# Self-attention on one Trainium2 core: the weighing turned round, and the output projection moved one tile behind

**Profiler page.** How to read it: one execution, slowest core, us unless ns; L and a number is a source line. 1 busy time by engine, 2 the same in 40 slices (tenths; PEclk the granted TensorE clock), 3 DMA queues, 4 the chain that set the end, 5 groups by cost and what they waited for, 6 DMA issues and landing times.

```text
span 888.3 us, 18400 instructions
## 1 busy us (share of the span) xinstructions
PE 842.9 (95%) x5206; PEld 558.1 (63%) x5207; DVE 492.2 (55%) x1262; ACT 378.5 (43%) x761; POOL 268.7 (30%) x491
## 2 busy tenths in 40 slices
PE   4999999979999999999899999999999999999995
PEld 2677666654444444444677777777777777777664
DVE  2566666666888888886785333333333333257663
ACT  1333333346666666667324223333333333322221
POOL 9334333320111111111327776000000000277771
PEclk9999999979999999999999999999999999999998
DMA  8665667942243231420002223133333333233331
GB/s 209 134 168 147 157 170 160 239 98 50 56 91 80 65 96 49 97 50 4 1 1 101 101 97 110 60 99 107 103 107 105 106 106 106 78 98 106 102 110 36
DMA packets 94482, 88.00 MB, mean 99 GB/s; under 512 B 12700, under 2 KB 83052, under 8 KB 94444
## 3 DMA queue, kind: packets, MB, share of 16 engines
q1 hardware_dynamic: 67648, 51.26, 23.6%
q10 hardware_dynamic: 20460, 18.95, 7.3%
q0 software_dynamic: 6336, 17.31, 6.1%
HBM read 51.04 MB, written 36.04 MB: 98 GB/s over the span
## 4 chain that ended last, share of the span: by engine, by line
PE 79%; POOL 6%; DVE 4%; issue 4%; ACT 3%; DMA 2%; SPq 1%; POOLq 0%; DVEq 0%; ACTq 0%
PE bank L1117 11%; PE bank L1040 10%; PE bank L1132 8%; PE bank L875 8%; PE bank L863 7%; PE bank L832 6%; POOL back L667 4%; PE bank L1057 4%; PE bank L715 3%; PE bank L762 2%; PE bank L1111 2%; PE bank L1124 2%; ACT arena L1276 2%; PE bank L1059 2%; PE bank L885 2%
## 5 line engine op out<-in xcount | busy, mean ns | idle before, releaser
L1479 DVE TENSOR_REDUCE nmax<-bank 128x2 f32<-128x512 f32 x256 | 164.8, 685 | 42.6 <-PE bank L832 40.4
L1040 PE MATMUL bank<-w13T,aT_all 128*128 128x352 f32 x448 | 151.3, 460 | 0.0
L667 POOL DMA_INDIRECT back<-y_rows,slot_i x66 | 66.9, 1014 | 222.0 <-DMA y_rows<-yg 203.2
L1276 ACT ACTIVATE arena<-bank 128x1024 f32<-128x1024 f32 x128 | 126.7, 1015 | 8.7 <-PE bank L863 8.6
L1117 PE MATMUL bank<-w13T,xgT 128*128 x324 | 109.5, 460 | 0.1
L1318 ACT ACTIVATE dsilu<-bank 128x176 f32<-128x176 f32 x112 | 35.6, 318 | 145.5 <-PE bank L1040 145.4
L1040 PEld LDWEIGHTS bank<-w13T,aT_all 128*128 128x128 f32 x448 | 79.3, 190 | 26.3
L832 PE MATMUL bank<-ks,qs 128*128 128x256 bf16 x512 | 80.7, 278 | 5.5 <-DVE nmax L1479 5.5
L1132 PE MATMUL bank<-w2T,hidT 128*128 x324 | 83.3, 380 | 0.9 <-ACT hidT L1357 0.6
L875 PE MATMUL bank<-arena,vs 128*32 128x256 f32 x1024 | 77.9, 389 | 0.2
L1753 DVE TENSOR_TENSOR hid<-bank,silu 128x176 f32<-128x176 f32 x81 | 27.7, 342 | 90.4 <-ACT silu L1353 90.4
(11 more groups left out here) (182 smaller groups left out, 1267.5 us busy)
## 6 DMA issues: line engine op xcount, KB each, us to landing
xg<-spare SPq DMA_DIRECT2D x81, 128.0 KB, 2.3
y_rows<-yg ACTq DMA_DIRECT2D x81, 128.0 KB, 2.3
spare<-w2T SPq DMA_DIRECT2D x64, 128.0 KB, 2.3
qs<-spare SPq DMA_DIRECT2D x32, 256.0 KB, 4.2
spare<-w2T SPq DMA_DIRECT2D x64, 96.0 KB, 3.9
ks<-spare SPq DMA_DIRECT2D x32, 192.0 KB, 3.3
aT_all<-in_L_ffn_w ACTq DMA_DIRECT2D x16, 352.0 KB
w2T<-in_ctx SPq DMA_DIRECT2D x32, 64.0 KB, 3.3
```

The costliest lines, as they stand in the source:

```text
L667: pool.indirect_dma_start(out=back[t % 3][:, k, :], out_offset=None, in_=y_rows[:, :], in_offset=bass.IndirectOffsetOnAxis(ap=slot_i[:, n: ...
L1040: mm = pe.matmul(bUp[n % 3], aT_all[:, t, c, :], w13T[:, 2 * m + h, c, :], start=(c == 0), stop=(c == DC - 1))
L1276: act.activation(prob2[:, k, :, :, :].rearrange("p c h q -> p (c h q)"), sT[k % 2][:, :], ACT.Exp, scale=SCALE).then_inc(s_ex, 1)
L1479: dve.tensor_reduce(nmax2[b][:, :, h % 2, h // 2], sS[h % 2][:, :].rearrange("p (c f) -> p c f", c=DC), AX.X, ALU.max, negate=True).then_i ...
```

**Old kernel.**

| what | before |
|---|---|
| median of three runs | 890.82 us (888.82 to 891.48) |
| the profiled execution, its time | 890.36 us |
| its span in the trace | 888.3 us |
| TensorE busy over the span | 842.9 us (95%) |
| VectorE, ScalarE busy | 492.2 us, 378.5 us |
| TensorE busy from 100 to 150 us | 48.60 of 50 us |
| VectorE busy from 100 to 150 us | 31.45 of 50 us |

**Reference program.**

```python
q, k, v = x @ Wq, x @ Wk, x @ Wv                 # (32, 64, 256) each
scores = einsum('bes,bfs->bef', qT, kT) / sqrt(8)    # (32, 256, 256)
weights = softmax(scores, axis=-1)
attn = swapaxes(einsum('bef,bfs->bes', weights, vT), 1, 2)
x = layernorm(x + attn @ Wo)
```

**Patch.**

- `weigh` takes the values as the stationary side and the exponentials as the moving one; sequence 0 writes columns 0 to 63 of the array's output and sequence 1 columns 64 to 127. The softmax sums come from a matmul with a block of ones, on all 64 rows of a half.
- `attention` takes the reciprocal of all sums (128 x 256) and multiplies into `attn`; two TensorE transposes (`turn_attn`) and a ScalarE copy (`copy_attn`) make `attnT` of it.
- `turn_attn` and `project_out` of a tile run in the next step, the projection to values ahead of the one to q and k. The norm runs one step later, and `split_x` two.
- The turned maxima go to another bank, and the order of the SyncE loads and of the work around the last tile is changed.

```diff
-        v_aug = [early(f"v_aug{p}", [P, DC, NB, S + 1]) for p in range(2)]
+        v_in = [early(f"v_in{p}", [P, DC, NB, S]) for p in range(2)]
+        ones_s = early("ones_s", [P, S])
+        attn = w2T[:, 22]
...
             sp.wait_ge(s_zero, 9)
+            load2(0, 0)
             for p in range(2):
-                load2(p, p)
                 step(T - 4 + p, p, True)
-            load2(2, 2)
+            load2(1, 1)
             for p in range(2):
                 step(T - 2 + p, p, False)
+            load2(2, 2)
...
             def weigh(t, p):
 
                 pe.wait_ge(s_p1, t + 1)
-                for e in range(DC):
+                if not isinstance(t, int) or t > 0:
+                    pe.wait_ge(s_aT, t)
+                for f in range(DC):
                     for b in range(NB):
-                        n = e * NB + b
-                        for f in range(DC):
-                            mm = pe.matmul(b7[:, n * (S + 1):(n + 1) * (S + 1)], prob1[:, b, f, e * P:(e + 1) * P],
-                                           v_aug[p][:, f, b, :], start=(f == 0), stop=(f == DC - 1))
+                        pe.matmul(b7[b * S:(b + 1) * S, D:2 * D], ones_s[:, :], prob1[:, b, f, :], start=(f == 0),
+                                  stop=(f == DC - 1))
+                for f in range(DC):
+                    for b in range(NB):
+                        mm = pe.matmul(b7[b * S:(b + 1) * S, 0:D], v_in[p][:, f, b, :], prob1[:, b, f, :], start=(f == 0),
+                                       stop=(f == DC - 1))
                 mm.then_inc(s_pv, 1)
 
+            def turn_attn(t):
+                pe.wait_ge(s_at, 2 * t + 2)
+                for c in range(DC):
+                    mm = pe.transpose(b7[:, c * P:(c + 1) * P], attn[:, c * P:(c + 1) * P], ident[:, :])
+                mm.then_inc(s_aTp, 1)
+
...
-            def step(t, p, more, i):
-
+            def step(t, p, i):
+
+                begun = not isinstance(t, int) or t > 0
+                project_v(t + 1)
+                if begun:
+                    turn_attn(t - 1)
                 turn_max(t)
-                project(t + 1, 1 - p)
+                project_qk(t + 1)
+                if begun:
+                    project_out(t - 1, b2[:, D:2 * D])
                 scores_T(t, p)
                 scores(t + 1, 1 - p)
                 turn_w13(t, p, 0, i + 1)
                 weigh(t, p)
-                if not isinstance(t, int):
+                if not isinstance(t, int) or t < T - 2:
                     front(t + 2, p, i + 1)
                 turn_w13(t, p, 1, i + 1)
-                project_out(t, b2[:, D:2 * D])
...
-                sums = b7[:, 0:DC * NB * (S + 1)].rearrange("p (n s) -> p n s", s=S + 1)
-                att.link(dve, dve.reciprocal(rec1[:, :], sums[:, :, S]))
-                att.did(dve.tensor_tensor(attnT[:, :, :, :].rearrange("p c b s -> p (c b) s"), sums[:, :, 0:S],
-                                          rec1[:, :].unsqueeze(2).to_broadcast([P, DC * NB, S]), ALU.mult))
+                att.link(dve, dve.reciprocal(rec1[:, :], b7[:, D:2 * D]))
+                if not isinstance(t, int) or t > 0:
+                    dve.wait_ge(s_aTp, t)
+                att.did(dve.tensor_tensor(attn[:, :], b7[:, 0:D], rec1[:, :], ALU.mult))
...
-            def step(t, p, more, i):
+            def step(t, p, i):
+                copy_v(t + 1, 1 - p)
+                if not isinstance(t, int) or t > 1:
+                    split_x(t - 2)
+                if not isinstance(t, int) or t > 0:
+                    norm1_sums(t - 1, b2[:, D:2 * D])
+                    norm1_scale(t - 1)
                 maxima(t + 1)
                 attention(t)
                 cut_maxima()
-                norm1_sums(t, b2[:, D:2 * D])
-                norm1_scale(t)
-                if not isinstance(t, int):
-                    copy_v(t + 2, p)
-                split_x(t)
```

More of the change, by code:

```diff
@@ L167, in layer @@
         prob1 = aT_all[:, 8:8 + NB * DC].rearrange("p (b f) c n -> p b f (c n)", b=NB)
-        rec1 = early("rec1", [P, DC * NB])
+        rec1 = w2T[:, 23]
         attnT = w2T[:, 9].rearrange("p (c b s) -> p c b s", c=DC, b=NB)
@@ L265, in layer @@
         s_at = sem("s_at")
+        s_aTp = sem("s_aTp")
+        s_aT = sem("s_aT")
         s_op = sem("s_op")
@@ L378, in tiles2, with tiles_late @@
             step(T - 2, 0, True, T // 2 - 1)
+        def tiles_late(eng, step):
+            for t in range(2):
+                step(t, t, 0)
+            with eng.Fori(1, T // 2 - 1) as i:
+                for p in range(2):
+                    step(2 * i + p, p, i)
+            step(T - 2, 0, T // 2 - 1)
         def tiles3(eng, step):
@@ L568, in _ @@
             con.did(pool.iota(row_i[:, :], pattern=[[0, 1]], base=0, channel_multiplier=1))
-            for p in range(2):
-                con.did(pool.memset(v_aug[p][:, :, :, S:S + 1], 1.0))
+            con.did(pool.memset(ones_s[:, :], 1.0))
             for c in range(DC):
@@ L707, in front, with project_qk @@
                 mm.then_inc(s_xTp, 1)
-            def project(t, p):
+            def project_qk(t):
                 pe.wait_ge(s_xT, t + 1)
@@ L716, in project, with project_v @@
                 mm.then_inc(s_qkp, 1)
-                if not isinstance(t, int) or t > 0:
-                    pe.wait_ge(s_ln, 3 * t - 2)
+            def project_v(t):
+                pe.wait_ge(s_xT, t + 1)
+                if not isinstance(t, int) or t > 2:
+                    pe.wait_ge(s_ln, 3 * t - 5)
                 for f in range(DC):
@@ L737, in turn_max @@
                 pe.wait_ge(s_np, 5 * t + 5)
+                if isinstance(t, int) and t == 0:
+                    pe.wait_ge(s_xT, 2)
                 for n in range(NB * DC):
-                    mm = pe.transpose(b7b[0:NPART, n * P:(n + 1) * P], nparts[:, n, :], identb[:, :])
+                    mm = pe.transpose(b0[:, :].bitcast(BF16)[0:NPART, 2 * D + n * P:2 * D + (n + 1) * P], nparts[:, n, :],
+                                      identb[:, :])
                 mm.then_inc(s_nTp, 1)
@@ L757, in weigh @@
                 pe.wait_ge(s_p1, t + 1)
-                for e in range(DC):
+                if not isinstance(t, int) or t > 0:
+                    pe.wait_ge(s_aT, t)
+                for f in range(DC):
                     for b in range(NB):
-                        n = e * NB + b
-                        for f in range(DC):
-                            mm = pe.matmul(b7[:, n * (S + 1):(n + 1) * (S + 1)], prob1[:, b, f, e * P:(e + 1) * P],
-                                           v_aug[p][:, f, b, :], start=(f == 0), stop=(f == DC - 1))
-                mm.then_inc(s_pv, 1)
-            def project_out(t, to):
-                pe.wait_ge(s_at, 2 * t + 2)
+                        pe.matmul(b7[b * S:(b + 1) * S, D:2 * D], ones_s[:, :], prob1[:, b, f, :], start=(f == 0),
[4 more added lines that the diff above has]
+                                       stop=(f == DC - 1))
+                mm.then_inc(s_pv, 1)
+            def turn_attn(t):
[3 more added lines that the diff above has]
+                mm.then_inc(s_aTp, 1)
+            def project_out(t, to):
+                pe.wait_ge(s_aT, t + 1)
+                if isinstance(t, int) and t == T - 1:
+                    pe.wait_ge(s_p1, T)
+                else:
+                    pe.wait_ge(s_v, min(t + 3, T) if isinstance(t, int) else t + 3)
                 for c in range(DC):
@@ L812, in step @@
                 weigh(t, p)
-                if not isinstance(t, int):
+                if not isinstance(t, int) or t < T - 2:
                     front(t + 2, p, i + 1)
                 turn_w13(t, p, 1, i + 1)
-                project_out(t, b2[:, D:2 * D])
             front(0, 0, 0)
             pe.wait_ge(s_w, 48)
-            project(0, 0)
+            project_qk(0)
+            project_v(0)
             scores(0, 0)
@@ L823, in _ @@
             pe.wait_ge(s_wo, 16)
-            tiles2(pe, step)
+            tiles_late(pe, step)
             sS = (b1, b2)
@@ L963, in first_scores @@
                 head_scores(n // H, 0, n // H, n % H, 0)
+            turn_attn(T - 2)
             turn_max(T - 1)
@@ L967, in _ @@
             turn_late(1)
+            project_out(T - 2, b2[:, D:2 * D])
             scores_T(T - 1, 1)
             pe.wait_ge(s_wT, DC * (T - 1) + 1)
-            pe.wait_ge(s_ln, 3 * (T - 1) + 1)
             loaded2(0, 0)
             first_scores(0)
-            first_scores(1)
             pe.wait_ge(s_w2, 16 * 6 * DC)
             turn_late(2)
+            pe.wait_ge(s_ln, 3 * (T - 1) + 1)
+            first_scores(1)
+            weigh(T - 1, 1)
             turn_late(3)
-            weigh(T - 1, 1)
-            turn_late(4)
             first_scores(2)
             first_scores(3)
+            turn_late(4)
+            turn_attn(T - 1)
+            first_scores(4)
             project_out(T - 1, b56[:, D:2 * D])
```

(38 more changed lines are left out.)

**After the run.** Slower: a run takes 4.1% more time than it did.

The changed kernel takes 927.54 us (median of four runs, 921.68 to 928.42) where the kernel before takes 890.4: 1.0414 times, with an interval of 1.0383 to 1.0445. That is some 37 us slower, and 3.5 us above the top of the predicted range.

What follows compares the result with a forecast made beforehand. TensorE was taken to set the pace, except where each step hangs on VectorE from weighing to turned maxima. 19 us over 15 steps plus 2 at the last tile gave 912 us, 8 in 10 between 899 and 924.

Steps and rivals of the forecast that it cites:

- The reciprocal grows by its elements, to about 1.6 us.: VectorE's reciprocal between weighing and turned maxima: 256 elements a partition instead of 4, 5.5 ns each more, 1.4 us longer.
- the line through the two short ones: Reciprocal timings used for the estimate: 182 ns for four elements, 248 ns for sixteen, so 5.5 ns for each more.
- TensorE's own work hardly changes.: Self-attention step: weighing stays about 1.86 us, two added transposes some 0.2 us, both projections near 0.9 us only change places.
- the sum: Predicted step length: weighing-to-turned-maxima stretch from 1.76 to about 3.2 us, rest of the step 0.1 to 0.2 us shorter.
- A step goes to about 11.05 us, 19 us over 15 steps.: Each self-attention step grows from 9.78 us as the VectorE stretch lengthens and TensorE has little to fill it.
- 0 to 5 us more at the last tile, 2 in the likeliest case.: End of self-attention: split rows come two tiles later, their stores hold back the queue, one load is moved away.
- the forecast wait: TensorE's existing 4.39 us wait for VectorE at the last tile, where 0 to 5 us more was put.
- Nothing behind the self-attention.: The prediction put no added time on anything after the self-attention's last tile.

**Why the prediction was wrong.**

The main cause of the measured outcome is the reciprocal of 128x256 sums, 1.76 us where that of 128x4 took 0.18, in the chain from the weighing to the turned maxima on which TensorE waits. With it cut back to four elements a partition the changed kernel took 900.39 us instead of 927.54; put alone into the kernel before, it made 927.26 us out of 890. A second part of the loss needs the first: behind the long reciprocal VectorE's small cuts of the maxima fall on GpSimd's operations, and with these made short the changed kernel took 911.78 us.

The direction and the main mechanism were forecast, and the time was not. Point by point:

- *The reciprocal grows by its elements, to about 1.6 us.* It took 1.757 or 1.758 us in every one of 16 uses, 0.16 more than forecast (the line through the two short ones gives 1.57). Right within a tenth.
- *TensorE's own work hardly changes.* Nearly right. The weighing on two column halves takes 1.88 us (from its start at 108.53 us to the next work at 110.41) where 1.86 were counted; measured in the same way it took 1.81 before (116.50 to 118.31). With a short reciprocal a step is 10.17 us against 9.78, so the rest of the change costs 0.4 us there, while the sum had taken 0.1 to 0.2 off for it; a wait of 0.24 us for ScalarE's copy ahead of the projection to values is in it.
- *A step goes to about 11.05 us, 19 us over 15 steps.* This is the step that failed, for want of a term for what the longer chain meets. The first full step took 11.04 us, and in a run in which GpSimd cut only 8 of the context's 256 columns all steps behind the first took 11.03 to 11.07. Two small misses cancel in that: from the reciprocal to the turned maxima it was put at about 3.2 us and took 2.96, and the rest of the step was put 0.1 to 0.2 us shorter and is 0.06 longer (8.08 us for 8.02). But in the kernel as changed the steps behind the first took 11.64 to 12.61. The sum held all that follows the reciprocal at its length of before, the cuts of the maxima among it. In the changed kernel these cuts fell on GpSimd's cutting of the context into parts, and took 1.27 us of busy time in the mean, where they take 0.68 undisturbed. That is some 9 us over the steps; 3 more came with two steps at a granted clock of 0.87 and 0.88. Together the 15 steps cost 27.7 us and not 19. The run with GpSimd on 8 columns took 911.78 us in all, but that this is the forecast of 912 is in part luck: there the 15 steps cost 15.6 us and not 19, the stretch behind them 3.3 and not 2, and the mixture 2.9 where nothing was put.
- *0 to 5 us more at the last tile, 2 in the likeliest case.* It was 5.4 us: 36.8 us from the last turning of the maxima to the cross-attention where it was 31.3. But it is not the forecast wait that grew: the wait of 4.39 us for VectorE became one of 2.1, and TensorE stood for 5.6 us of the stretch where it had stood for 6.6. It was busy for 31.2 us, at a granted clock of 0.73, and for 22.9 us at 1.00 when the reciprocal and GpSimd's cutting were both made short, on the same work. So the clock has much to do with it: this stretch took 28.8 us at a granted clock of 1.00 with the reciprocal and GpSimd's cutting both made short, 34.2 at 0.83 with the reciprocal short alone, 34.6 at 0.80 with GpSimd's cutting short alone, and 36.8 at 0.73 in the changed kernel. What the moved load and the later stores did to it by themselves was not tried.
- *Nothing behind the self-attention.* The cross-attention is indeed the same (220.8 us against 220.7), but 4.6 us were lost in the mixture, whose code is not touched: the granted clock there was 0.86 for the first 24 us, and 1.00 before. With GpSimd on 8 columns it was 0.86 in the same place too, and 0.79 with both made short; with the reciprocal short alone, and with the long reciprocal alone in the kernel before, it was 1.00. So it follows neither the reciprocal nor the collisions, and executions of one kernel differ too: one of the four of the changed kernel took 921.68 us at a mean granted clock of 0.985, the others 927.19 to 928.42 at 0.972 to 0.975. What decides this was not found out.

The collision could have been read before the change was timed: the trace of the kernel before holds one cut of 0.61 us beside an operation of GpSimd that ends within 0.02 us of it:

```profile
169.74 0.67 POOL L602 TENSOR_TENSOR w2T<-w2T 128x256 f32<-128x256 f32 x1 [0.18 <-POOL w2T L601]
169.82 0.61 DVE L1413 TENSOR_TENSOR nparts<-nrest,nparts 128x4 bf16<-128x4 f32 x1
```

The Trainium skill states the rule in SBUF — State Buffer, Who interferes with whom: VectorE and GpSimd share a pair of ports as an exclusive lock, which a copy or cast in a two-port mode takes, and which an operation with two SBUF inputs needs against a GpSimd operation that reads SBUF. This case agrees: the subtractions and casts on SBUF went from 0.16 and 0.18 us to as much as 0.67 and 0.62 us beside GpSimd, while the reciprocal, which reads PSUM, took 1.757 or 1.758 us in every step, with GpSimd running at its side in most of them.

On the reciprocal, the Trainium skill says in VectorE: DVE Perf Modes, First, the fixed hardware budget, that it is an iterative division with a repeat count of 8. In this case's trace one more element a partition takes (1757 - 182) / 252 = 6.25 ns, which by the 0.96 GHz that the page's specifications give VectorE is an estimated 6 cycles and not 8; what one repeat takes no run here shows.

**What to carry to other kernels.**

Before a result is turned so that the small side of a division becomes the large one, price the division by its elements a partition: here 252 more elements cost 1.58 us on an engine on which TensorE waited, while the weighing's matmuls themselves took only 0.07 us more. When an operation on a chain grows, everything behind it moves too: look up what the other engines do in the stretch that it moves into, as GpSimd's operations cost VectorE 0.59 us a step here. And a first full step that meets nothing (11.04 us) and is shorter than the later ones (11.64 and more) tells the chain's own length from what meets it.

**What the runs showed of the hardware that was not expected.**

- A VectorE operation on four elements a partition takes 0.16 to 0.18 us, but up to 0.67 us beside a GpSimd operation on 256. The lengthened ones end as that operation ends, so their length is its remaining time and not their own work.
- Which of them is lengthened depends on what GpSimd does. At the start of the changed kernel a subtraction of two SBUF tiles takes its 0.16 us in the middle of a GpSimd memset, and the cast behind it takes 1.54 us, up to 0.03 us behind the memset's end; the trace of the kernel before has the same 0.16 and 1.54 us there:

```profile
17.71 1.83 POOL L608 MEMSET ks<- 128x2048 bf16 x1
17.83 0.16 DVE L1464 TENSOR_TENSOR nrest<-nmax,nparts 128x4 f32<-128x4 f32 x1
18.03 1.54 DVE L1465 CAST nparts<-nrest 128x4 bf16<-128x4 f32 x1
```

- The reciprocal's cost grows nearly evenly with its elements: 182 ns for 4 elements, 248 for 16, 1757 for 256, which is 5.5 ns for each more up to 16 and 6.3 from there on.
- Matmuls that write 64 output columns each, in turn on the two halves, run two at a time: 16 records of 256 columns in 1.88 us (0.117 us each), where four records of 256 columns on all 128 output columns take 0.96 us (0.24 each).
